# Shared experts of a mixture computed beside the collecting of the routed rows, not in the slot stage

## What was changed

The shared experts leave `assign_slots`, which keeps only the loading of their weights; `XT`, the turned normalized rows, and the weights now live until the mixture ends. In `collect` the units run in another order (both halves of 512 rows one after the other), one for each pair of blocks: `sums` of a unit stand on VectorE before the routed additions of a pair, hidden products two units ahead on TensorE. Gathered rows get four buffers there (`NB`), bias products one PSUM bank, the loops over pairs are unrolled, and a stored pair also waits for its shared units.

```diff
-def shared_experts(nc, m, X, XT, combine, blob, F):
-
-    NT = 512
-    UNITS = B * P // NT
-    SUB = NT // P
+def shared_experts(nc, m, PS, X, XT, combine, wb, w_in, F, pairs_added):
+
+    NT, SUB = 512, 4
     W1, BI = 2 * KD * F, 2
-    wb = m.sb("ex_w", [P, 2, blob.shape[2]])
     h, sg = m.sb("ex_h", [P, 2, NT]), m.sb("ex_sg", [P, 2, NT])
-    PS = m.stack.enter_context(m.nc.psum_tensor(f"{m.layer}_ex_ps", [P, 6, 512], F32))
-    w_in = [m.sem("w_in0"), m.sem("w_in1")]
-    h_done, act_done, h_ready, y_done, added = (m.sem(n) for n in ("h_done", "act_done", "h_ready", "y_done", "ex_added"))
-
-    def loads(sp):
-        for e in range(2):
-            sp.dma_start(wb[:, e, :], blob[e, :, :]).then_inc(w_in[e], 16)
+    h_done, act_done, h_ready, y_done, added = (m.sem(n) for n in ("ex_h_done", "ex_act_done", "ex_h_ready", "ex_y_done", "ex_added"))
...
-        e, n = divmod(g, UNITS)
+        n, e = divmod(g, 2)
...
-                last = nc.tensor.matmul(PS[:, 2 * (n % 2) + f, :], wb[:, e, (f * KD + d) * P:(f * KD + d + 1) * P],
+                last = nc.tensor.matmul(PS[:, 2 * e + f, :], wb[:, e, (f * KD + d) * P:(f * KD + d + 1) * P],
...
+    def activation(act, g):
+        e = g % 2
+        act.wait_ge(h_done, 2 * g + 1)
+        if g >= 2:
+            act.wait_ge(h_ready, g - 1)
+        nc.scalar.activation(sg[:, e, :], PS[:, 2 * e, :], ACT.Silu, bias=wb[:, e, W1:W1 + 1]).then_inc(act_done, 1)
...
-        e, n = divmod(g, UNITS)
+        e = g % 2
...
-        e, n = divmod(g, UNITS)
+        n, e = divmod(g, 2)
+        if e:
+            pairs_added(dve, g)
+        elif g == 0:
+            pairs_added(dve, 1)
         for s in range(SUB):
             b = SUB * n + s
             if s % 2 == 0:
                 dve.wait_ge(y_done, 2 * g + s // 2 + 1)
-                if g >= UNITS:
-                    dve.wait_ge(added, 2 * (g - UNITS) + s // 2 + 1)
+                if e:
+                    dve.wait_ge(added, 2 * (g - 1) + s // 2 + 1)
             acc = nc.vector.scalar_tensor_tensor(X[:, b, :], PS[:, 4 + s // 2, (s % 2) * D:(s % 2 + 1) * D], combine[:, b, e:e + 1],
                                                  X[:, b, :], ALU.mult, ALU.add)
             if s % 2:
                 acc.then_inc(added, 1)
-    return loads, hidden, outputs, activations, gate, sums
+
+    def units_added(engine, g):
+        engine.wait_ge(added, 2 * g)
+    return hidden, outputs, activation, gate, sums, units_added
...
@@ -1003,8 +1000,6 @@
...
-        if shared is not None:
-            load_shared, hidden, outputs, activations, gate, sums = shared_experts(nc, m, *shared)
...
@@ -1023,7 +1018,9 @@
             @block.sync
             def _(sp):
                 if shared is not None:
-                    load_shared(sp)
+                    blob, wb, w_in = shared
+                    for e in range(2):
+                        sp.dma_start(wb[:, e, :], blob[e, :, :]).then_inc(w_in[e], 16)
                 G = E // 8
                 N = bias_sb.shape[2]
...
@@ -1062,8 +1059,6 @@
                 c.do(nc.vector.tensor_scalar(place[:, :], place[:, :], float(E - 1), None, ALU.min))
                 nc.vector.tensor_scalar(diagonal[:, :], ident[:, :], place[:, 0:1], None, ALU.mult).then_inc(te_ready, 1)
 
-                if shared is not None:
-                    gate(dve, 0)
                 c.do(nc.vector.tensor_tensor(t[:, :], src[:, :], tiles[:, :], ALU.subtract))
...
@@ -1071,9 +1066,6 @@
                     c.do(nc.vector.tensor_tensor(hit[:, :, :], n_f[:, :, :], spread(chosen[:, :, k], E), ALU.is_equal))
                     c.do(nc.vector.tensor_tensor(hit[:, :, :], hit[:, :, :], position[:, :, :], ALU.mult))
                     c.do(nc.vector.tensor_reduce(slot[:, :, k], hit[:, :, :], AXIS.X, ALU.add))
-                    if shared is not None and k % 2:
-                        gate(dve, k // 2 + 1)
-                        sums(dve, k // 2)
                 rounded(tile_of[:, :, :], slot[:, :, :], 1.0 / P, -63.5 / P)
                 nc.vector.scalar_tensor_tensor(place_of[:, :, :], tile_of[:, :, :], -float(P), slot[:, :, :], ALU.mult, ALU.add)\
                   .then_inc(slots_ready, 1)
@@ -1090,20 +1082,11 @@
                         last = nc.vector.tensor_scalar(in_tile[:, u, k, :], across[:, 0:TILES], row(tile_of, b)[:, k:k + 1], col(ids, b),
                                                        ALU.is_equal, ALU.mult)
                     last.then_inc(tile_ready, 1)
-                if shared is not None:
-                    for b in range(B):
-                        if b % 3 == 0:
-                            g = 3 + b // 3
-                            if g < 8:
-                                gate(dve, g)
-                            sums(dve, g - 1)
-                        run(b, b % 2)
-                else:
-                    run(0, 0)
-                    run(1, 1)
-                    with dve.Fori(1, B // 2) as j:
-                        run(2 * j, 0)
-                        run(2 * j + 1, 1)
+                run(0, 0)
+                run(1, 1)
+                with dve.Fori(1, B // 2) as j:
+                    run(2 * j, 0)
+                    run(2 * j + 1, 1)
                 dve.wait_ge(entered, B)
                 nc.vector.tensor_copy(token[:, :], table).then_inc(chain, 1)
...
@@ -1119,9 +1102,6 @@
                 for b in range(B):
                     last = nc.tensor.matmul(counts, every[:, :], picked[:, b, :], start=(b == 0), stop=(b == B - 1))
                 last.then_inc(ranked, 1)
-                if shared is not None:
-                    hidden(pe, 0)
-                    hidden(pe, 1)
                 pe.wait_ge(te_ready, 1)
                 nc.tensor.matmul(te, every_f[:, :], diagonal[:, :], start=True, stop=True).then_inc(te_done, 1)
 
@@ -1132,18 +1112,6 @@
                         last = nc.tensor.matmul(table, in_place[:, u, k, :], in_tile[:, u, k, :], start=(first and k == 0),
                                                 stop=(last_one and k == K - 1))
                     last.then_inc(entered, 1)
-                if shared is not None:
-                    outputs(pe, 0)
-                    hidden(pe, 2)
-                    outputs(pe, 1)
-                    for b in range(B):
-                        if b % 3 == 0:
-                            g = 3 + b // 3
-                            if g < 8:
-                                hidden(pe, g)
-                            outputs(pe, g - 1)
-                        run(b, b % 2, b == 0, b == B - 1)
-                    return
                 run(0, 0, True, False)
                 run(1, 1, False, False)
...
-
...
@@ -1372,17 +1334,17 @@
         PS = stack.enter_context(nc.psum_tensor(f"{layer}_collect_ps", [P, 8, 512], F32))
         t_done, t_copied, r_done, r_added = (m.sem(n) for n in ("t_done", "t_copied", "r_done", "r_added"))
 
-        def bias_products(pe, p):
+        def bias_products(pe, p, banks=2):
             if p:
                 pe.wait_ge(t_copied, p)
             for k in range(2):
                 last = nc.tensor.transpose(PS[:, 0, k * P:(k + 1) * P], combine[:, 2 * p + k, :], ident[:, :])
             last.then_inc(t_done, 1)
             pe.wait_ge(t_copied, p + 1)
-            if p >= 2:
-                pe.wait_ge(r_added, p - 1)
+            if p >= banks:
+                pe.wait_ge(r_added, p - banks + 1)
             for k in range(2):
-                last = nc.tensor.matmul(PS[:, 1 + p % 2, k * D:(k + 1) * D], cT[:, p % 2, k * P:(k + 1) * P], b2[0:E, :], start=True, stop=True)
+                last = nc.tensor.matmul(PS[:, 1 + p % banks, k * D:(k + 1) * D], cT[:, p % 2, k * P:(k + 1) * P], b2[0:E, :], start=True, stop=True)
             last.then_inc(r_done, 1)
 
         def copy_turned(act, p):
@@ -1397,6 +1359,11 @@
             move_context, context_product, copy_context, _ = context_products(nc, m, PS[:, 3:6, :], *context)
             PLACED = (range(0, 5), range(5, 10), range(10, UNITS))
             BIASES = (range(0, 3), range(3, 5), range(5, 7))
+        if shared is not None:
+
+            def pairs_added(dve, pairs):
+                dve.wait_ge(added, 2 * K * pairs)
+            hidden, outputs, activation, gate, shared_sums, units_added = shared_experts(nc, m, PS[:, 2:8, :], X, *shared, pairs_added)
         with nc.Block() as block:
 
...
@@ -1431,18 +1398,32 @@
                 def _(sp):
                     for p in range(B // 2):
                         sp.wait_ge(added, K * (2 * p + 2))
+                        units_added(sp, 2 * (p // 2) + 2)
                         sp.dma_start(out[2 * p:2 * p + 2, :, :].rearrange("b p d -> p b d"), X[:, 2 * p:2 * p + 2, :]).then_inc(stored, 16)
                     sp.wait_ge(stored, 16 * B // 2)
 
                 @block.tensor
                 def _(pe):
+                    bias_products(pe, 0, 1)
+                    hidden(pe, 0)
+                    hidden(pe, 1)
```

(72 more changed lines are left out.)

## What the kernel has to compute

```python
def _L3_ffn_ref(x, gw, gb, w1, b1, w3, b3, w2, b2, sw1, sb1, sw3, sb3, sw2, sb2):
    ...
    weights, indices = _gate(xf, gw, gb)
    cw = jnp.zeros((T, E), xf.dtype).at[jnp.arange(T)[:, None], indices].add(weights)

    def body(y, p):
        w1e, b1e, w3e, b3e, w2e, b2e, we = p
        h = jax.nn.silu(xf @ w1e + b1e) * (xf @ w3e + b3e)
        return (y + we[:, None] * (h @ w2e + b2e), None)
    y0 = jnp.zeros_like(xf)
    y, _ = jax.lax.scan(body, y0, (w1, b1, w3, b3, w2, b2, cw.T))
    z = jax.nn.silu(xf @ sw1 + sb1) * (xf @ sw3 + sb3) @ sw2 + sb2
    return (y + z).reshape(shape)
...
x = x + _L3_ffn_ref(_layernorm(x, axis=-1), ...)
```

## Baseline

| | |
|---|---|
| measured time, median of 3 runs | 1599.07 us (1597.87 to 1599.64) |
| profiled execution: its time / its span | 1596.59 us / 1594.8 us |
| busy share of the span | PE 76%, DVE 63%, ACT 44%, POOL 41% |
| slot stage of the last mixture | 1203.1 to 1295.6 us |
| one block of rows of the slot table on VectorE (L1087, L1090) | 1.56 us from start to start |
| routed stage | 1295.9 to 1500.8 us |
| collecting stage | 1503.2 us to the end at 1594.8 us |
| VectorE in the collecting, mean of one: result addition L1482 / bias addition L1472 / index cast L1467 | 0.485 / 0.69 / 0.17 us |
| TensorE in the collecting, a pair of blocks: L1379 and L1385 | 0.69 and 2.04 us |
| 1199 to 1279 us: PE busy, granted clock | 52.83 us, 0.78 |
| 1279 to 1500 us: PE busy, granted clock | 186.62 us, 0.92 |
| 1500 to 1595 us: PE busy, granted clock | 21.74 us, 0.51 |

### Profiler output for the unedited kernel

One profiled execution on the slowest core, in us unless ns is written; L12 is line 12 of the kernel. 1 busy time (PEld: TensorE's weight loads), 2 busy tenths in 40 slices (PEclk: granted clock), 3 DMA queues, 4 the chain that ended last, 5 costly groups with the idle time before them and its releaser, 6 DMA issues. The chain is left out here.

```text
span 1594.8 us, 31497 instructions
## 1 busy us (share of the span) xinstructions
PE 1205.6 (76%) x8039; PEld 845.9 (53%) x8041; DVE 999.7 (63%) x2404; ACT 702.1 (44%) x1377; POOL 654.3 (41%) x832
## 2 busy tenths in 40 slices
PE   3997379998848859947789977599736668989720
PEld 1665356675535534425667756377533346767510
DVE  4996623325769953896468845588678545555444
ACT  3885033342348854757068831488511013333200
POOL 3773042214647710310057731377400045555476
PEclk9997589998979979968979976699857779999855
DMA  4331232213611110012111100434111124345443
GB/s 140 118 118 65 73 122 64 66 50 115 186 41 40 33 60 1 0 33 79 29 33 35 31 13 1 151 118 155 65 37 60 62 58 132 122 132 114 107 125 112
DMA packets 110101, 123.30 MB, mean 77 GB/s; under 512 B 19555, under 2 KB 95180, under 8 KB 108876
## 3 DMA queue, kind: packets, MB, share of 16 engines
q1 hardware_dynamic: 98892, 92.00, 18.2%
q0 software_dynamic: 11136, 30.42, 7.3%
HBM read 89.85 MB, written 32.51 MB: 77 GB/s over the span
## 5 line engine op out<-in xcount | busy, mean ns | idle before, releaser
L357 POOL TENSOR_TENSOR a_t<-a_t,a_mx 128x512 f32<-128x512 f32 x256 | 267.3, 1050 | 124.9 <-DVE a_mx L375 116.4
L369 DVE TENSOR_TENSOR a_t<-a_ps,a_bias 128x512 f32<-128x512 f32 x256 | 169.4, 683 | 45.0 <-PE a_ps L501 41.1
L1349 PE MATMUL f_re_ps<-f_w_in,f_re_xT 128*128 x544 | 188.7, 471 | 0.0
L517 PE MATMUL a_ps<-ident,a_p 128*128 128x128 f32 x1024 | 170.2, 290 | 22.6 <-ACT a_p L453 12.4
L445 ACT ACTIVATE a_pT<-a_ps 128x512 f32<-128x512 f32 x256 | 152.7, 596 | 49.1 <-PE a_ps L517 47.7
L453 ACT ACTIVATE a_p<-a_t 128x512 f32<-128x512 f32 x256 | 160.3, 628 | 27.1 <-POOL a_t L357 26.5
L375 DVE TENSOR_REDUCE a_mx<-a_t 128x4 f32<-128x512 f32 x256 | 170.1, 676 | 0.0
L517 PEld LDWEIGHTS a_ps<-ident,a_p 128*128 128x128 f32 x1024 | 110.1, 143 | 87.6 <-issue 74.1
L1232 POOL DMA_INDIRECT f_re_xg<-f_rows_in,f_re_index x136 | 131.4, 966 | 54.7 <-issue 54.1
L1283 DVE TENSOR_TENSOR f_re_hin<-f_re_ps,f_bias 128x256 f32<-128x256 f32 (+1 forms) x136 | 68.4, 503 | 120.2 <-PE f_re_ps L1349 115.9
L1358 PE MATMUL f_re_ps<-f_w_out,f_re_hT 128*128 x512 | 135.0, 385 | 0.0
(11 more groups left out here) (305 smaller groups left out, 2268.3 us busy)
## 6 DMA issues: line engine op xcount, KB each, us to landing
f_rows_out<-f_re_y SPq DMA_DIRECT2D x136, 128.0 KB, 1.7
f_w_out<-in_L_w SPq DMA_DIRECT2D x16, 512.0 KB, 5.6
f_w_in<-in_L_w SPq DMA_DIRECT2D x8, 1024.0 KB, 5.2
a_kM<-in_ctxT SPq DMA_DIRECT2D x256, 16.0 KB, 1.6
a_vraw<-in_ctx SPq DMA_DIRECT2D x32, 128.0 KB, 2.1
f_w_in<-in_L_w SPq DMA_DIRECT2D x8, 512.0 KB, 3.8
f_rows_in<-f_np_xn SPq DMA_DIRECT2D x16, 256.0 KB, 2.1
a_kM<-a_KT SPq DMA_DIRECT2D x256, 16.0 KB, 1.7
```

Source lines behind the costliest of these rows:

```text
L357: nc.gpsimd.tensor_tensor(tc_, tc_, mx[:, c, :].unsqueeze(2).to_broadcast([P, T4, P]), ALU.subtract)\
L369: nc.vector.tensor_tensor(t_sb[:, c, :].rearrange("p (t s) -> p t s", t=T4), ps_s[:, c, :].rearrange("p (t s) -> p t s", t=T4), b.unsqueez ...
L517: last = nc.tensor.transpose(ps_t[turned_in(u, c)][:, t * P:(t + 1) * P], p_sb[:, c, t * P:(t + 1) * P], ident[:, :])
L1349: last = nc.tensor.matmul(PS[:, 2 + u, 0:FG], xT[:, u, d, :], w_in[:, one(expert(1)), d, :].rearrange("p o n -> p (o n)"), start=(d == 0), ...
```

## A guess before measuring

The prediction took VectorE to bound the slot stage and GpSimd's gathers to pace the collecting. From 1599 us it took 46.5 for the slot stage and added 1.5 for the collecting: 1554 us, range 1546 to 1568.

## Measured

Faster: a run takes 3.2% less time than it did.

The changed kernel takes 1548.62 us (median; 1547.26 to 1552.52), the kernel before beside it 1599.36 us (1597.87 to 1603.33): 50.7 us less, ratio 0.9683 with a 95% interval of 0.9657 to 0.9709. The profiled execution took 1547.28 us with a span of 1545.6 us; before, the span was 1594.8 us.

| stretch | before | after |
|---|---|---|
| slot stage, first VectorE instruction to the end of the token copy | 1203.10 to 1295.61: 92.5 us | 1203.64 to 1249.49: 45.9 us |
| routed stage, first index cast to the last copy | 1295.93 to 1500.79: 204.9 us | 1249.81 to 1453.79: 204.0 us |
| collecting, GpSimd's first instruction to the start of its last gather | 1503.51 to 1587.48: 84.0 us | 1456.49 to 1538.18: 81.7 us |
| start of the last gather to the end | 7.3 us | 7.4 us |

What follows compares the result with a forecast made beforehand.

Steps and rivals of the forecast that it cites:

- VectorE bounds the slot stage: Slot stage of the last mixture: VectorE sets its end, and moving the shared experts out takes 46.5 us from it.
- 48.4 us of gates, sums and waits: Slot stage, VectorE: gates 6.0 us, sums 15.2, waits for TensorE 23.9 and 3.3; counted as 46.5 for overlap.
- GpSimd paces the collecting: Collecting stage: GpSimd's gathers set the pace, 84 us for 16 blocks, 5.3 us a block or 10.6 a pair.
- about 7.9 us a pair of blocks: Collecting, VectorE: sums, bias addition, index casts, a gate and four shared sums per pair, under GpSimd's 10.6 us.
- TensorE fits under GpSimd's 10.6 us a pair: Collecting, TensorE at its fast level: hidden, output and bias products need about 8.2 us a pair.
- 2.7 us for the bias: Collecting: TensorE's bias work per pair, a term of its forecast 8.2 us.
- The rival: Collecting: TensorE stays slow, about 14 us a pair, +30 us; with colder clock and slower GpSimd 1603 us; chance of slower 0.01.
- a colder clock in the routed stage: Routed stage: colder clock and slower gathers, part of the way to 1603 us, not sized alone; chance of slower 0.01.
- The collecting costs 1.5 us more: Collecting: hides the shared experts except for a start-up, less short waits removed; counted as +1.5 us.
- 2 us of GpSimd's short waits: Collecting: four buffers take away GpSimd's short waits, worth about 2 us.
- a start-up: Collecting's start: VectorE waits for the first hidden products; not sized separately, included in the +1.5 us.
- Slower gathers beside a busier VectorE: Collecting: GpSimd descriptors slow beside busy VectorE, part of the way to 1603 us, not sized alone; chance of slower 0.01.

## Looking back

### Why the prediction was right, and which of its terms were off

The main cause of the measured 50.7 us is that VectorE, which set the length of the slot stage, no longer carries the shared experts there (21.2 us of its own instructions and 27.2 us of waits for TensorE), while GpSimd, which sets the length of the collecting, leaves room for them: the slot stage fell from 92.5 to 45.9 us, and taking the shared experts out of the changed kernel altogether gave 0.9672 of the kernel before, 1550.05 us, where the changed kernel with them gave 0.9683, 1548.62 us.

- **VectorE bounds the slot stage, and the move takes 46.5 us from it.** Right: 46.6 us by the timelines. The prediction's 48.4 us of gates, sums and waits were cut to 46.5 for overlap without a row for how much; four sums in a row take 1.65 to 1.74 us and not 1.90, which bears most of that cut out. Work and waits are separate: with the experts left in the slot stage and only their hidden products placed one unit earlier, the waits fell from 27.2 to 10.4 us and the kernel took 1584.31 us against 1601.45. The order was thus worth about 17 us, the move about 29 more. Of the waits ahead of the gates, some 7.6 us were TensorE's low clock, which no step of the prediction names: four times the hidden products took 5.06 to 5.80 us, and 3.60 at the full clock.
- **GpSimd paces the collecting, at 5.3 us a block of rows.** Right. From its first instruction to the start of its last gather it took 81.7 us with the shared experts' work and 81.5 with that work left out, 5.1 us from block to block. VectorE, forecast at about 7.9 us a pair of blocks (the terms named for it add up to 7.6), was busy 7.2. Its wait for gathered rows shrank from 35.7 us to 16.2, which is where its added 19.2 us of gates and sums went. The Trainium skill, in Perfetto Trace Analysis, section Optimization Strategy, says that where the most-contended engine changes over time, interleaving those regimes may help; the trace agrees, with 46.6 us gained in a stage bound by VectorE and nothing paid for the shared experts in one bound by GpSimd.
- **TensorE fits under GpSimd's 10.6 us a pair at its fast level.** Right. From one unit's output products to the next unit's TensorE took 7.2 us where nothing held it, less than the 8.2 forecast: the 2.7 us for the bias in that sum were read at the low level, and at the full clock its records took 0.38 and 1.13 us. The mean granted clock of the stage went from 0.50 to 0.81. The rival, TensorE kept at 1.2 GHz and pacing the stage, did not come: the low level shows at the start and behind pauses, and lengthened nothing. Nor did a colder clock in the routed stage: its granted clock was 0.93 before and after, and the stage became 0.9 us shorter.
- **The collecting costs 1.5 us more: 2 us of GpSimd's short waits gained, which leaves some 3.5 us for a start-up.** This is the step that was off, and its start-up came from no row. The stage became 2.3 us shorter. The 2 us were right: the kernel before with four buffers and its loop over pairs unrolled took 81.8 us from GpSimd's first instruction to its last gather instead of 84.0. The start-up was mis-sized: VectorE did wait 8.63 us for the first hidden products, but the added buffers absorbed all of it, so its price is 0 and not 3.5 us. With two buffers in the changed kernel a price appears, 2.22 and 2.10 us of waiting on GpSimd, and the kernel took 1555.61 us. I had named the buffers as what carries GpSimd through the start, and then still charged for it.
- **The total, 1554 us in a range of 1546 to 1568.** 1548.62 us is inside, in its lower part. Of the 5.4 us too many, 3.8 are the collecting (+1.5 forecast, -2.3 measured); 0.9 are a routed stage that was a little shorter in the profiled executions. The rest is less than the medians' own spread.
- **Slower gathers beside a busier VectorE**, another part of the prediction's rival, did not come: 965 ns a gather against 971 before and 968 without the shared experts. The Trainium skill, in SBUF — State Buffer, section Who interferes with whom, states that a VectorE instruction with at most one SBUF input, outside its two-port modes, does not contend with GpSimd. The added gates and sums each read one tensor from PSUM and one from SBUF, and beside them a column of scalars from SBUF; if that column is not counted as an input, the rule covers them, and the trace agrees.

### What to carry to other kernels

For each stage, find the engine that sets its length, and count independent work against that engine only: the same shared experts, some 20 us of VectorE and 42 us of TensorE, cost 46.6 us with their waits in a stage that VectorE bounds and nothing in one that GpSimd's gathers pace. Before moving work, look at whether the wait it causes is one of order; here a good third of the slot stage's gain was to be had by issuing the products one unit earlier. And when filler work starts late, give the pacing engine enough buffers to run through that start: here two cost 4.3 us, four nothing.

### What the runs showed of the hardware

- TensorE's clock fell and returned within the changed kernel's collecting. Stretch by stretch (the start and end in us, its length, busy us of PE, PEld, DVE, ACT and POOL with their counts, the granted clock, the DMA share, GB/s):

```profile
1456.00:1463.00 7.00, 6.29 (x11) 3.17 (x12) 0.38 (x4) 0.49 (x2) 5.16 (x7) 0.59 0.25 75
...
1482.00:1503.00 21.00, 19.77 (x66) 11.40 (x64) 16.83 (x38) 3.07 (x6) 16.65 (x21) 1.00 0.45 129
1503.00:1512.00 9.00, 6.70 (x14) 4.61 (x15) 5.84 (x14) 0.12 (x1) 7.15 (x10) 0.62 0.43 128
1512.00:1518.00 6.00, 5.49 (x19) 3.08 (x18) 5.63 (x13) 1.06 (x2) 4.61 (x7) 1.00 0.47 142
```

After an idle stretch of 2.92 us the stage begins mostly at the low level, 1.2 GHz, and the first two units' hidden products take 9.58 us together where a later unit takes 3.60. From 1466 to 1503 us the granted clock is full, 2.4 GHz, and a pair costs TensorE 7.2 us. Behind a pause of 2.60 us the bias products (L1347) take 2.04 us instead of 1.13 and the output products (L942) 3.78 instead of 2.00; then the clock is full again. Nothing of this lengthened the stage, which GpSimd paces.

- A gather's bar on GpSimd, 0.95 us, is not its transfer: the rows land 2.8 us (median) after the issue, and VectorE's last additions start 2.76 us after the last bar begins. The Trainium skill, in Perfetto Trace Analysis, section DMA Instruction — SWDGE (GPSIMD), says that the profiler's end is when the last processor has written its descriptors; the trace agrees, and it is this bar with its 0.30 us of issue, not the transfer, that paces the stage.
